# Slot tables for each step of a quantised layer, a second buffer for mixing weights, and separate buffers and banks for the last tile

## What was changed

The offsets are now one table for each unit (units 0 to 5 share one), and each has a slot for every step of the quantised layer: the split of its input (`split3`), `smooth`, `scales` (with the rounding), `turn` (with the gate and up product), `silu`, `inter` and `last`. The third mixing weights have two buffers in turn, loaded up to two groups ahead, each with its own semaphore. The last tile takes a second set of the quantised layer's buffers, which lies where the gate weights of layer 1 were, and three banks that nothing else uses by then, in place of those that it shared with all tiles.

```diff
-SMOOTH, SCALES, ROUND, TURN, SILU, INTER, LAST = 1, 2, 2, 3, 4, 5, 6
-OFFSETS = {4: {"mix1": (6, 8, 9, 10), "down1": (11, 12, 13, 14), "mix2": (12, 13, 14, 15), "small": (15, 16), "route": 16,
-               "base": (19, 20, 23, 25), "plus": (16, 18, 19, 21), "lora_turn": 22, "lora": (22, 22, 23, 25),
-               "cond3": (26, 29, 32, 35)},
-           2: {"down1": (11, 12), "mix2": (12, 13), "small": (14,), "route": 14, "base": (17, 18), "plus": (14, 16),
-               "lora_turn": 20, "lora": (20, 20), "cond3": (22, 25)}}
+TABLE0 = {"mix1": (6, 8, 9, 10), "down1": (11, 12, 13, 14), "mix2": (12, 13, 14, 15), "small": (15, 16), "route": 16,
+    "base": (19, 20, 23, 25), "plus": (16, 18, 19, 21), "lora_turn": 22, "lora": (22, 22, 23, 25),
+    "cond3": (26, 29, 32, 35), "split3": (24, 27, 30, 33), "smooth": (27, 30, 33, 36),
+    "scales": (28, 31, 34, 37), "turn": (29, 32, 35, 38), "silu": (30, 33, 36, 39), "inter": (31, 34, 37, 40),
+    "last": (32, 35, 38, 41)}
+TABLE1 = {"mix1": (5, 6, 7, 10), "down1": (11, 12, 13, 14), "mix2": (12, 13, 14, 15), "small": (15, 16), "route": 16,
+    "base": (19, 20, 23, 25), "plus": (16, 18, 19, 20), "lora_turn": 21, "lora": (22, 23, 24, 25),
+    "cond3": (26, 29, 32, 35), "split3": (24, 26, 30, 30), "smooth": (27, 29, 33, 35),
+    "scales": (28, 31, 34, 37), "turn": (29, 32, 35, 38), "silu": (30, 33, 36, 41), "inter": (31, 34, 37, 42),
+    "last": (33, 35, 38, 43)}
+TABLE2 = {"down1": (11, 12), "mix2": (12, 13), "small": (15,), "route": 15, "base": (16, 19), "plus": (12, 13),
+    "lora_turn": 22, "lora": (22, 22), "cond3": (24, 27), "split3": (22, 23), "smooth": (25, 27),
+    "scales": (26, 30), "turn": (27, 33), "silu": (28, 35), "inter": (31, 37), "last": (33, 44)}
+TABLE3 = {"down1": (11, 12), "mix2": (12, 13), "small": (14,), "route": 14, "base": (16, 17), "plus": (12, 14),
+    "lora_turn": 21, "lora": (21, 22), "cond3": (23, 27), "split3": (22, 22), "smooth": (24, 28),
+    "scales": (30, 30), "turn": (36, 36), "silu": (42, 44), "inter": (44, 45), "last": (46, 50)}
+OFFSETS = [TABLE0, TABLE0, TABLE0, TABLE0, TABLE0, TABLE0, TABLE1, TABLE2, TABLE3]
...
+def lane_of(w):
+
+    return int(w == TILES - 1)
...
-MIX3_LOAD = [COND3_SLOT[GT * k - 1] + 1 if k else START[1] for k in range(GROUPS)]
+MIX3_LOAD = [COND3_SLOT[GT * (k - 1) - 1] + 1 if k > 1 else START[1] for k in range(GROUPS)]
...
+    h.lane = [quantised(f0, ""), quantised(Room(nc, gate_at), "_last")]
...
+        turn_banks, gu_banks = (out_bank[2], hid_bank[0][:, :]), (out_bank[3], hid_bank[1][:, :])
+        down_banks = (small_bank, mix_bank)
...
             def rows3(k):
-                wait(sp, s_amm, GT * k)
+                wait(sp, s_amm, GT * (k - 1))
                 sp.wait_ge(s_zero, 4)
-                matrices(3, k, h.mix3, s_mix3)
+                matrices(3, k, [v[:, k % 2, :, :] for v in h.mix3], s_mix3[k % 2])
...
             def cond3(w):
+                k, n = w // GT, lane_of(w)
                 pe.wait_ge(s_yl, w + 1)
                 if w % GT == 0:
-                    pe.wait_ge(s_mix3, 128 * (w // GT + 1))
-                wait(pe, s_aread, emitted["cond3"])
-                wait(pe, s_qT, emitted["turn"])
-                emitted["cond3"] += 1
-                passes(turn_bank, [([v[:, w % GT, :] for v in h.mix3], [v[:, w % 2, :] for v in h.ys])]).then_inc(s_amm, 1)
+                    pe.wait_ge(s_mix3[k % 2], 128 * (k // 2 + 1))
+                if n == 0:
+                    wait(pe, s_aread, emitted["cond3"])
+                    wait(pe, s_qT, emitted["turn"])
+                    emitted["cond3"] += 1
+                else:
+                    pe.wait_ge(s_silu, F1C * len(UNITS))
+                passes(turn_banks[n], [([v[:, k % 2, w % GT, :] for v in h.mix3], [v[:, w % 2, :] for v in h.ys])]
+                       ).then_inc(s_amm, 1)
...
-                for _, w in due(slot, "cond3", TURN):
+                for _, w in due(slot, "turn"):
                     turn(w)
-                for _, w in due(slot, "cond3", LAST):
+                for _, w in due(slot, "last"):
                     turn_inter(w)
```

More of the change, by code:

```diff
@@ L103, with quantised @@
     pass
+def quantised(room, name):
+    v = Held()
+    v.xgu = room.take("x_gate_up" + name, [P, 2, D], F32)
+    v.cbf = room.take("cond_bf16" + name, [P, D], BF16)
+    v.q = room.take("q_gate_up" + name, [P, 2, D], BF16)
+    v.qT = room.take("qT" + name, [P, 2 * KD, P], BF16)
+    v.am = room.take("abs_max" + name, [P, 2], F32)
+    v.qscale, v.qrec = room.take("q_scale" + name, [P, 2], F32), room.take("q_reciprocal" + name, [P, 2], F32)
+    v.gt, v.ut = room.take("gate_out" + name, [P, I3], F32), room.take("up_out" + name, [P, I3], F32)
+    v.ib, v.xi = room.take("inter_bf16" + name, [P, I3], BF16), room.take("inter_smooth" + name, [P, I3], F32)
+    v.iam = room.take("inter_abs_max" + name, [P, 1], F32)
+    v.iscale, v.irec = room.take("inter_scale" + name, [P, 1], F32), room.take("inter_reciprocal" + name, [P, 1], F32)
+    v.qi, v.qiT = room.take("q_inter" + name, [P, I3], BF16), room.take("q_interT" + name, [P, 2, P], BF16)
+    v.o3 = room.take("down_out" + name, [P, D], F32)
+    return v
 BANKS = 8
@@ L146, in allocate @@
     h.cT2 = [second.take(f"condT2_{s}", [P, KD, GR], F16) for s in ("high", "low")]
+    h.mix3 = [second.take(f"mix3_{s}", [P, 2, GT, P], F16) for s in ("high", "low")]
     both = Room(nc, max(first.at, second.at))
@@ L151, in allocate @@
     h.b2 = both.take("b2_rows", [P, D], F32)
+    gate_at = both.at
     h.gate = both.take("oct_gate", [P, KD, F1], F16)
@@ L167, in allocate @@
     h.hid = [first.take(f"hidden_{s}", [P, 3, GR], F16) for s in ("high", "low")]
+    hidden_end = first.at
     h.x3 = first.take("x_shifted", [P, 2, JB, XW], F16)
     h.mix2 = [second.take(f"mix2_{s}", [P, GT, P], F16) for s in ("high", "low")]
-    h.mix3 = [second.take(f"mix3_{s}", [P, GT, P], F16) for s in ("high", "low")]
     h.rowb2 = second.take("row_bias2", [P, GR], F32)
+    second.at = max(second.at, hidden_end)
     h.xb += [second.take(f"x{b}", [P, GT, D], F32) for b in range(2, 4)]
@@ L287, in plan @@
     for u, (g, first, n) in enumerate(UNITS):
-        ats = OFFSETS[n][kind]
+        ats = OFFSETS[u][kind]
         for i, at in enumerate(ats if isinstance(ats, tuple) else (ats,)):
@@ L291, in plan @@
     return out
-TILED = ("down1", "mix2", "base", "plus", "lora", "cond3")
-PLAN = {kind: plan(kind) for kind in OFFSETS[4] if kind != "mix1"}
+TILED = ("down1", "mix2", "base", "plus", "lora", "cond3", "split3", "smooth", "scales", "turn", "silu", "inter", "last")
+PLAN = {kind: plan(kind) for kind in OFFSETS[0] if kind != "mix1"}
+def lane_of(w):
+    return int(w == TILES - 1)
 def due(slot, kind, later=0):
@@ L307, in chunk_of @@
     return u, f if f < F1C else None
-ROUNDS_END = max(PLAN["cond3"]) + LAST + 1
-MIXES = sorted([(START[g - 1] + OFFSETS[4]["mix1"][t], 1, GT * g + t) for g in range(1, GROUPS) for t in range(GT)]
+ROUNDS_END = max(PLAN["last"]) + 1
+MIXES = sorted([(START[g - 1] + OFFSETS[g - 1]["mix1"][t], 1, GT * g + t) for g in range(1, GROUPS) for t in range(GT)]
                + [(slot, 2, w) for slot, keys in PLAN["mix2"].items() for _, w in keys])
@@ L354, in layers, with turn_view, inter_view @@
         mix_bank, small_bank = aux[:, 0:512], aux[:, 512:1024]
-        turn_bank, gu_bank = out_bank[2], out_bank[3]
         smalls = small_bank[:, 0:2 * SM].rearrange("p (t e) -> p t e", t=2)
-        qT_view = turn_bank.bitcast(BF16).rearrange("p (c r) -> p c r", r=P)
-        qiT_view = small_bank[:, 0:P].bitcast(BF16).rearrange("p (c r) -> p c r", r=P)
+        turn_banks, gu_banks = (out_bank[2], hid_bank[0][:, :]), (out_bank[3], hid_bank[1][:, :])
+        down_banks = (small_bank, mix_bank)
+        def turn_view(n):
+            return turn_banks[n].bitcast(BF16).rearrange("p (c r) -> p c r", r=P)
+        def inter_view(n):
+            return down_banks[n][:, 0:P].bitcast(BF16).rearrange("p (c r) -> p c r", r=P)
         xb, xs, x3, mix, rowb, cT, c32, h32, hid, hid1 = (
@@ L395, in layers @@
         s_yout = [sem(f"s_yout{b}") for b in range(GT)]
-        s_rowb2, s_mix2, s_mix3 = sem("s_rowb2"), sem("s_mix2"), sem("s_mix3")
+        s_rowb2, s_mix2 = sem("s_rowb2"), sem("s_mix2")
+        s_mix3 = [sem(f"s_mix3{p}") for p in range(2)]
         s_small, s_hA, s_lg, s_lmax, s_lexp = sem("s_small"), sem("s_hA"), sem("s_lg"), sem("s_lmax"), sem("s_lexp")
@@ L828, in second @@
                                          ).then_inc(s_silu, 1)
-                for _, w in due(slot, "cond3", SILU):
+                for _, w in due(slot, "silu"):
                     silu_out(w)
-                for _, w in due(slot, "cond3", ROUND):
+                for _, w in due(slot, "scales"):
                     round_in(w)
-                for _, w in due(slot, "cond3", INTER):
+                for _, w in due(slot, "inter"):
                     round_inter(w)
@@ L843, in second @@
```

(81 more changed lines are left out.)

55 lines of the change are left out of this document (27 added, 28 removed).

## The computation

```python
# cond of layers 1 to 3: attention over 8 kernels gives a 32x32 matrix per batch entry
out = jnp.einsum('boi,bih->boh', agg_w, x) + agg_b[:, :, None]

# layer 2
base_out = jnp.einsum('btd,od->bto', x, base_W) + base_b
probs = jax.nn.softmax(jnp.einsum('btd,nd->btn', x, router_W) + router_b, axis=-1)
topk_p, topk_i = jax.lax.top_k(probs, E)          # weights w per expert from these
h = jnp.einsum('btd,erd->bter', x, A)
lora = jnp.einsum('bter,eor->bto', h * w[..., None], B) * SCALING

# layer 3
def _dynamic_quant(x, inv_smooth):
    xs = x.astype(jnp.float32) * inv_smooth
    scale = jnp.maximum(jnp.max(jnp.abs(xs), axis=-1, keepdims=True) / QMAX, 1e-08)
    return jnp.clip(jnp.round(xs / scale), -QMAX, QMAX), scale
x_flat = x.reshape(-1, H).astype(jnp.bfloat16)
qg, sg = _dynamic_quant(x_flat, inv_gate)
qu, su = _dynamic_quant(x_flat, inv_up)
gate_out = _quant_gemm(qg, sg, w_gate, s_wgate)
up_out = _quant_gemm(qu, su, w_up, s_wup)
inter = jnp.clip(jax.nn.silu(gate_out) * up_out, -10, 10).astype(jnp.bfloat16)
qi, si = _dynamic_quant(inter, inv_inter)
out = _quant_gemm(qi, si, w_down, s_wdown)
```

## Where the time went without the edit

| | us |
|---|---|
| median of 3 runs (lowest, highest) | 1640.69 (1639.33, 1642.48) |
| the profiled execution's own time | 1637.64 |
| its span in the trace | 1635.6 |
| TensorE busy, whole span | 1516.9 (93%) |
| TensorE busy, 1055 to 1240 us (granted clock 1.00) | 181.65 of 185 |
| TensorE busy, 1240 to 1430 us (1.00) | 186.65 of 190 |
| TensorE busy, 1430 to 1530 us (0.97) | 84.89 of 100 |
| TensorE busy, 1560 to 1580 us (0.80) | 14.00 of 20 |
| TensorE busy, 1600 to 1620 us (0.50) | 4.97 of 20 |

### One profiled run, no edit

The page is one execution under the profiler, slowest core; times in us unless marked ns, Lnnn a source line. Parts: engine busy times, 40 slices in busy tenths (PEclk is TensorE's granted clock), DMA queues, the critical chain, the costliest instruction groups (busy, mean ns, idle before and its releaser), DMA issues.

```text
span 1635.6 us, 25610 instructions
## 1 busy us (share of the span) xinstructions
PE 1516.9 (93%) x10442; PEld 806.2 (49%) x10472; DVE 656.3 (40%) x1365; ACT 529.3 (32%) x906; POOL 731.7 (45%) x662
## 2 busy tenths in 40 slices
PE   3889999999999999999999999999999999988772
PEld 3445444545545454454454455555555455565531
DVE  3432213243322442511132337464655647474463
ACT  1323211131311111111142436353644546354432
POOL 1432323324243332424334456565666666565442
PEclk9999989999999999999999999999999999999885
DMA  9331303123040312207030001110101110000000
GB/s 255 90 103 61 92 26 110 46 76 79 1 132 15 98 40 67 79 17 207 1 106 7 10 2 31 39 30 15 49 15 42 29 41 16 14 23 14 15 26 13
DMA packets 107658, 87.34 MB, mean 53 GB/s; under 512 B 51072, under 2 KB 83440, under 8 KB 107543
## 3 DMA queue, kind: packets, MB, share of 16 engines
q1 hardware_dynamic: 100631, 82.74, 17.7%
q10 hardware_dynamic: 6912, 2.96, 0.7%
HBM read 57.34 MB, written 26.94 MB: 52 GB/s over the span
## 4 chain that ended last, share of the span: by engine, by line
PE 81%; DVE 5%; ACT 5%; DMA 3%; issue 2%; POOL 2%; SPq 1%; POOLq 0%; ACTq 0%; DVEq 0%
PE hidden_bank L1623 14%; PE outs_bank L1634 9%; PE outs_bank L1440 8%; PE outs_bank L1442 8%; PE outs_bank L1441 8%; PE hidden_bank L1440 6%; PE hidden_bank L1441 6%; PE hidden_bank L1442 6%; PE aux_bank L1474 4%; PE outs_bank L1705 2%; PE aux_bank L1440 1%; PE aux_bank L1442 1%; PE aux_bank L1441 1%; DMA x_shifted<-x_padded_low 1%; DMA x_padded_low<-x_low 1%
## 5 line engine op out<-in xcount | busy, mean ns | idle before, releaser
L1008 POOL TENSOR_TENSOR hidden_low<-hidden,hidden_high 128x512 f16<-128x512 f32 x128 | 156.2, 1220 | 488.9 <-DVE hidden_high L1415 488.9
L888 ACT ACTIVATE hidden<-hidden_bank,b 128x512 f32<-128x512 f32 x128 | 88.0, 687 | 581.6 <-PE hidden_bank L1442 580.8
L1440 PE MATMUL hidden_bank<-condT_high,w_high 128*128 128x512 f16 x512 | 197.8, 386 | 8.2 <-ACT hidden L888 4.8
L1441 PE MATMUL hidden_bank<-condT_low,w_high 128*128 128x512 f16 x512 | 197.7, 386 | 0.0
L1442 PE MATMUL hidden_bank<-condT_high,w_low 128*128 128x512 f16 x512 | 197.3, 385 | 0.0
L1415 DVE CAST hidden_high<-hidden 128x512 f16<-128x512 f32 x128 | 59.8, 467 | 339.9 <-ACT hidden L888 339.8
L1440 PE MATMUL outs_bank<-w_high,hidden_high 128*128 128x512 f16 x512 | 194.3, 380 | 0.0
L1441 PE MATMUL outs_bank<-w_low,hidden_high 128*128 128x512 f16 x512 | 194.2, 379 | 0.0
L1442 PE MATMUL outs_bank<-w_high,hidden_low 128*128 128x512 f16 x512 | 194.0, 379 | 0.0
L972 POOL TENSOR_TENSOR hidden_low<-hidden,hidden_high 128x512 f16<-128x512 f32 (+3 forms) x99 | 104.0, 1050 | 185.5 <-ACT hidden_high L840 185.4
L1623 PE MATMUL hidden_bank<-condT_high,oct_gate 128*128 128x512 f16 (+3 forms) x396 | 137.8, 357 | 9.9 <-ACT b_rows L827 8.9
(11 more groups left out here) (242 smaller groups left out, 2677.7 us busy)
## 6 DMA issues: line engine op xcount, KB each, us to landing
x_between<-x SPq DMA_DIRECT2D x8, 1024.0 KB, 4.3
x<-x_between SPq DMA_DIRECT2D x8, 1024.0 KB, 5.2
out<-x SPq DMA_DIRECT2D x32, 256.0 KB, 2.0
x<-in_x SPq DMA_DIRECT2D x7, 1024.0 KB, 5.4
row_bias<-cond_bias SPq DMA_DIRECT2D x22, 256.0 KB, 3.7
x_shifted<-x_padded_high SPq DMA_DIRECT2D x32, 130.0 KB, 2.5
x_shifted<-x_padded_low SPq DMA_DIRECT2D x32, 130.0 KB, 3.0
x_shifted<-x_padded_high SPq DMA_DIRECT2D x32, 129.8 KB, 2.9
```

The source lines that it names most:

```text
L888: nc.scalar.activation(h32[:, f % 2, :], hid_bank[f % 2][:, :], ACT.Gelu_apprx_tanh, bias=h.b1[:, f:f + 1], scale=1.0 / WS).then_inc(s_act ...
L1008: nc.gpsimd.tensor_tensor(hid[1][:, f % 3, :], h32[:, f % 2, :], hid[0][:, f % 3, :], ALU.subtract).then_inc(s_hl0, 1)
L1440: nc.tensor.matmul(out_ap, left[0], right[0], start=start and k == 0, stop=False)
L1441: nc.tensor.matmul(out_ap, left[0], right[1], start=False, stop=False)
```

## Forecast, written ahead of the run

TensorE was taken to bound the kernel until its last 100 us, with the change acting almost only there. The terms 6.2 + 5.5 + 9 = 20.7 us from 1640.7 gave about 1620 us, range 1612 to 1629.

## Timing with the edit

Change in run time: -1.2%.

The kernel takes 1618.43 us (median of 4 runs, 1616.72 to 1619.44) against 1640.01 us for the kernel before on the same chip (4 runs, 1637.94 to 1642.48): a ratio of 0.9875, 95% interval 0.9859 to 0.9892, or 21.6 us less. The profiled execution took 1617.83 us; its span is 1615.7 us.

The account below looks back on a forecast made before the run.

Parts of the forecast that it names:

- with two buffers they are there in advance ... 6.2 us go, nearly in full: Third mixing weights of the last group: a second buffer removes TensorE's 6.2 us wait for their load, nearly in full.
- this product moves behind the hidden chunks: The product using the last group's third mixing weights also moves behind the last hidden chunks; counted within the same 6.2 us.
- Routing: Last two tiles, logits to low-rank transpose, 17.1 us: moving earlier tiles' quantised steps to later slots saves 5 to 6 us.
- The last tile: Own bank and buffers let its GpSimd scaling follow its neighbour's by 2.3 us, not 12.2: 9.9 less 1, so 9 us.
- The first six units: Units whose new tables give the old slots: nothing expected from them.

## Looking back

### Why the prediction was right, and where its steps were not

The time, 1618.43 us, lay close to the 1620 that were predicted, but two of the three terms were wrong (6.2 and 5.5 us, of which 0 and 1.8 came), and a gain that the prediction did not name made up for them. Places below are told by their distance from one product shortly after 1430 us, up to which the kernels take the same time but for variation.

**The step that failed: "with two buffers they are there in advance ... 6.2 us go, nearly in full".** The second mixing buffer by itself, put into the kernel before, left the time unchanged: 1.0007 (0.9993 to 1.002). TensorE stood 6.07 us one slot later instead, for the turn of tile 27. Its rounded input was ready only 4.2 us into that stand, and its bank held tile 28's product, which ScalarE read only at the end of it. And the changed kernel with one mixing buffer was as fast as with two (ratios 0.9861 and 0.9875, intervals overlapping; 0.2 us apart in the traces): tile 28's product now stands behind a down product, and it started with no wait some 8 us after the last transfer had been handed over. The stand was there in the trace, but it covered a second wait of the same queue, and the prediction priced the one that it saw.

**The main cause, which the prediction left out: the slots of the two units before the last.** TensorE is 12.5 us earlier at the last hidden chunk. With the old offsets put back in the seventh and eighth unit alone, 11.4 of them were lost, and the kernel took 1626.84 us (ratio 0.9935); with those of the seventh alone put back, 4.3 were lost (1621.43 us). The new slots without either set of new buffers took 1625.82 us, a ratio of 0.9937, or about 10 us less than the kernel before. Part of what they do can be read at tile 27: in the changed kernel GpSimd scales it as soon as ScalarE has read the product, ahead of other tiles' work, the low-rank product of unit 7 stands between, and tile 28's product waits until the turn is out of the bank. The turn follows the product after 8.5 us and waits 1.8 us; with the two buffers alone it was 11.9 us (1540.57 to 1552.47), 6.07 of them idle:

```profile
1531.78 0.38 PE L1493 MATMUL outs_bank<-y_high,mix_high 128*128 128x512 f16 x1
...
1540.28 0.62 PE L1758 MATMUL outs_bank<-identb,q_gate_up 128*128 128x128 bf16 x8 [1.80 <-ACT q_gate_up L847]
```

The prediction did say that this product moves behind the hidden chunks, but counted only the weights with it.

Two fifths of the 12.5 us are clock: on the way to the last hidden chunk TensorE was busy 97.26 us before and 92.48 us after for about the same matmuls (731 and 734), at a mean granted clock of 0.94 and 1.00, and idle 22.8 and 15.1 us. So 4.8 us are faster products and 7.7 us shorter waits. Before, the clock over the stand and the products behind it (1540.45 to 1552.22 us) was 0.71, between the two levels of 1.2 and 2.4 GHz; the last 11.2 us before the same place after the change were at 0.95. The 4.3 us of the seventh unit's slots are nearly all clock (3.9 us), the other 7.1 nearly all waits (6.7 us). The prediction named no such share. The split isn't sharper than about a microsecond: two traces with the same slots up to there differ by 1.2 us in it, all of it TensorE's busy time.

**Routing: 5 to 6 us were expected, 1.8 came.** VectorE's part shrank as foreseen: from the logits to the end of the last routing step 16.2 us before and 10.5 after, 5.7 us less. But TensorE took the result 0.9 us later before and 4.8 us later after, since the transposes stood in its queue behind a turn, a gate and a down product of other tiles; the last 1.05 us went to the bank of that down product, which VectorE had to read first. The wait had moved from one in-order queue to another. Putting tile 29's turn behind it brought the transposes 1.7 us nearer to the logits, but the end came 4.9 us later, counted from the logits: ScalarE read the last tile's product only after tile 29's silu and rounding. The Trainium skill, TensorE: Matmul & The Clock Gate, in the section "Architectural detail: the array is 16× 32×32, not 1× 128×128", has ScalarE and VectorE as strict first-in-first-out queues, with only weight loads pulled ahead on TensorE. The traces agree: the transposes, whose input was ready at 1578.8 us, start at 1583.59, behind the products that stand ahead of them.

**The last tile: 9 us expected, 9.4 measured.** This term was right in kind and size. With shared buffers and banks put back, and with them the last two tiles' old distances, the stretch from tile 30's third product to the last addition is 33.0 us, as before the change; with its own it is 23.6 us. The lag of the last tile fell from 12.2 to 2.2 us, and of these 10 us half a microsecond came back, where 1 us was allowed for; in that stretch the last tile's turn waited 1.17 us for ScalarE.

**The first six units.** Nothing was expected and nothing came: TensorE is busy 182.09 of 185 us and 187.80 of 190 us there, against 181.65 and 186.65 before.

So the sum of the terms, 6.2 + 5.5 + 9, met the time by luck: in the trace it is 12.5 - 0.5 + 1.8 + 9.4. The -0.5 stands between the last hidden chunk and the logits, where TensorE now waits 3.8 us for the split of tile 31 (2.15 us before).

### What to carry to other kernels

A stand in the chain is worth its length only if whatever comes next in the same queue would have been ready without it; before pricing it, walk the next few entries of that queue back through their own chains and their banks. Where every engine follows one list of slots, the order can be worth more than the buffers: here slots alone gave about 10 us and a second buffer nothing. When such waits shrink, look at the clock too: here 4.8 of 12.5 us were TensorE's busy time, for about the same products. At the end of a program, where nothing is left to interleave, separate buffers and banks let two chains of short steps run side by side, and the gain is the lag between them, less the engine time that they share.

### What the runs showed of the hardware

Each change of ScalarE's function set cost 1.28 us in these traces and nothing beside it. The nine traces have 54 such loads from 1430 us on: each took 1.28 us and started within 0.03 us of the end of the operation before it, and behind 42 of them the next operation started within 0.02 us; behind the other 12 ScalarE waited for VectorE. In the kernel with tile 29's turn moved the load starts at 1586.85 us, 0.02 us after the operation before it ended (1586.14 + 0.69), and the silu starts at 1588.14. The Trainium skill, ScalarE: Activation LUTs, under what ACT_TABLE_LOAD costs, gives about 1283 ns for the load, with which this agrees, and a drain of about 1380 ns on top, which these rows don't show; by it the switch would take 2.66 us.

The start of the stretch that all these kernels share varied from 1430.0 to 1438.4 us over nine traces. Two of them, the changed kernel and the one with tile 29's turn moved, hold the same slots and buffers up to there and still differ by 5.5 us (1435.4 and 1430.0); the cause is open. Terms of 1 to 4 us could be read only as distances within a trace.
